# Scaled fp16 projections with rows turned by DMA, and sign products made inside the last attention layer

## The edit

- W and x are scaled, each by a power of two of its own from its norm, ahead of the split, and their parts are fp16. The parts of x are turned by DMA, four row tiles to a group. The keys product has W as its stationary operand, so the keys come out turned.
- In the last attention layer the weight is turned and its signs are made during the first two tiles. VectorE makes the bits of tile t from the centred rows, a DMA turns them, TensorE multiplies them after the mix of tile t+1, ScalarE copies the product to fp16, and it is stored in DRAM.
- The binary layer loads the products in four pieces, between its first four tiles of adj, and starts with the sums.

```diff
...
@@ -201,43 +216,49 @@
...
-        w = sb("w", [P, 2, DC, W2], F32R)
+        w16 = sb("w16", [P, 2, DC, W2], F16)
...
-        x_rows = sb("x_rows", [P, 2, D], F32)
-        x_t = sb("x_t", [P, 2, 2, D], F32R)
-        keys = sb("keys", [P, 2, 2, D], F16)
-        turned_x = ps("turned_x", [P, 2, BANK], F32)
-        p_values = ps("p_values", [P, 2, BANK], F32)
-        p_keys = ps("p_keys", [P, 2, BANK], F32)
-        p_turned_k = ps("p_turned_k", [P, 2, BANK], F32)
...
+        x_rows = sb("x_rows", [P, RING, D], F32)
+        x16 = sb("x16", [P, RING, 2, D], F16)
+        x_t = sb("x_t", [P, 2, 2 * DC, GROUP * P], F16)
+        p_values = ps("p_values", [P, 4, BANK], F32)
+        p_keys = ps("p_keys", [P, DC, BANK], F32)
...
             @block.sync
             def _(sp):
...
+                def turn_x(t):
+                    g, j = group_of(t), t % GROUP
+                    sp.wait_ge(x_lo, t + 1)
+                    if g >= 2:
+                        sp.wait_ge(keys_done, DC * (g - 1))
+                    sp.dma_start_transpose(
+                        x_t[:, g % 2, :, j * P:(j + 1) * P],
+                        x16[:, t % RING].rearrange("p h d -> p (h d)")).then_inc(x_turned[t % RING], 16)
...
+                for t in range(T):
+                    turn_x(t)
+                    if t + RING < T:
+                        load_x(t + RING)
...
             @block.scalar
             def _(act):
...
+                def halve_x(t):
+                    act.wait_ge(x_loaded[t % RING], landed_x(t))
+                    if t >= RING:
+                        act.wait_ge(x_turned[t % RING], landed_x(t - RING))
+                    act.activation(x16[:, t % RING, HI], x_rows[:, t % RING], ACT.Copy,
+                                   scale=scales[:, X_SCALE:X_SCALE + 1]).then_inc(x_hi, 1)
...
+                act.activation(small[:, 4:6], small[:, 2:4], ACT.Sqrt).then_inc(root_ready, 1)
+                act.wait_ge(parts_ready, 1)
+                halve_x(0)
+                for c in range(DC):
+                    act.activation(w16[:, HI, c], w_raw[:, c], ACT.Copy,
+                                   scale=scales[:, W_SCALE:W_SCALE + 1]).then_inc(w_hi, 1)
...
+                for t in range(T):
+                    if t + AHEAD < T:
+                        halve_x(t + AHEAD)
                     act.wait_ge(values_done, t + 1)
...
+                    act.activation(values[:, HI, t], p_values[:, t % 4], ACT.Copy,
+                                   scale=1.0 / TOP).then_inc(values_hi, 1)
+                    g = group_of(t)
+                    if t == members(g)[-1]:
+                        used = len(members(g)) * P
+                        for c in range(DC):
+                            act.wait_ge(keys_done, g * DC + c + 1)
+                            act.activation(keys_t[:, HI, c, g * BANK:g * BANK + used], p_keys[:, c, 0:used], ACT.Copy,
+                                           scale=1.0 / TOP).then_inc(keys_hi, 1)
...
-                chain.link(dve.tensor_tensor(small[:, 5:6], small[:, 0:1], small[:, 1:2], ALU.mult))
-                dve.tensor_scalar(small[:, 2:3], small[:, 5:6], LEAST_BOUND, None, ALU.max).then_inc(bound_ready, 1)
-
+                dve.tensor_scalar(small[:, 2:4], small[:, 0:2], LEAST_BOUND, None, ALU.max).then_inc(bound_ready, 1)
...
+                dve.tensor_tensor(scales[:, W_SCALE:X_SCALE + 1].bitcast(U32),
+                                  small[:, 8:10].bitcast(U32), exponent[:], ALU.bitwise_and).then_inc(parts_ready, 1)
+                dve.wait_ge(parts_ready, 1)
+                halve_x(0)
+                for c in range(DC):
+                    dve.wait_ge(w_hi, c + 1)
+                    dve.scalar_tensor_tensor(out=w16[:, LO, c], in0=w_raw[:, c],
+                                             scalar=scales[:, W_SCALE:W_SCALE + 1], in1=w16[:, HI, c],
+                                             op0=ALU.mult, op1=ALU.subtract).then_inc(w_split, 1)
...
             @block.tensor
             def _(pe):
...
+                def make_values(t):
+                    g, j = group_of(t), t % GROUP
+                    pe.wait_ge(x_turned[t % RING], landed_x(t))
+                    if t >= 4:
+                        pe.wait_ge(values_lo, t - 3)
                     for c in range(DC):
-                        last = pe.transpose(turned_x[:, b, c * P:(c + 1) * P],
-                                            x_rows[:, b, c * P:(c + 1) * P], ident[:])
-                    last.then_inc(x_turned, 1)
-
-                def product(bank, t, b, columns):
...
+                        if t == 0:
+                            pe.wait_ge(w_split, c + 1)
+                        for n, (xh, wh) in enumerate(parts):
+                            last = pe.matmul(p_values[:, t % 4], x_t[:, g % 2, xh * DC + c, j * P:(j + 1) * P],
+                                             w16[:, wh, c, 0:D],
+                                             start=(c == 0 and n == 0), stop=(c == DC - 1 and n == 2))
+                    last.then_inc(values_done, 1)
...
+                def make_keys(g, m):
+                    used = len(members(g)) * P
+                    if g >= 1:
+                        pe.wait_ge(keys_lo, (g - 1) * DC + m + 1)
...
                         for n, (xh, wh) in enumerate(parts):
-                            last = pe.matmul(bank, x_t[:, b, xh, c * P:(c + 1) * P], w[:, wh, c, columns],
+                            last = pe.matmul(p_keys[:, m, 0:used], w16[:, wh, c, D + m * P:D + (m + 1) * P],
+                                             x_t[:, g % 2, xh * DC + c, 0:used],
                                              start=(c == 0 and n == 0), stop=(c == DC - 1 and n == 2))
...
-                def turn_keys(t, b):
...
-                            last = pe.transpose(turned_k[:, b, half, c, :],
-                                                keys[:, b, half, c * P:(c + 1) * P], ident16[:])
...
+                    last.then_inc(keys_done, 1)
...
+                for g in range(G):
+                    for t in members(g):
+                        make_values(t)
+                    for m in range(DC):
+                        make_keys(g, m)
...
+            p_products = ps("p_products", [P, BANK], F32)
+            p_weight = ps("p_weight", [P, BANK], F32)
...
+            signs_t = w_half[:, 0].rearrange("p (c n) -> p c n", n=D)
...
+                def turn_bits(t):
+                    sp.wait_ge(above, t + 1)
+                    if t >= 1:
+                        sp.wait_ge(products_done, t)
+                    sp.dma_start_transpose(bits_t, bits).then_inc(bits_turned, 16)
...
+                def store_products(t):
+                    sp.wait_ge(products_kept, t + 1)
+                    sp.dma_start(products_out[t * P:(t + 1) * P, :],
+                                 product_rows[:, t % 2]).then_inc(products_stored[t % 2], 16)
...
+                        if last_layer:
+                            turn_bits(t - 1)
                         load_x(t)
+                        if last_layer and t >= 3:
+                            store_products(t - 3)
                 store(T - 1)
+                if last_layer:
+                    turn_bits(T - 1)
+                    for t in range(T - 3, T):
+                        store_products(t)
+                    for b in (0, 1):
...
+                def product(t):
+                    if fixed(t) and t == 0:
+                        pe.wait_ge(signs_made, DC)
+                    pe.wait_ge(bits_turned, 16 * (t + 1))
+                    if from_tile(t, 1):
+                        pe.wait_ge(products_kept, t)
+                    for c in range(DC):
+                        last = pe.matmul(p_products[:], bits_t[:, c, :], signs_t[:, c],
+                                         start=(c == 0), stop=(c == DC - 1))
...
...
                 for t, b in row_tiles(pe, T):
+                    if last_layer and fixed(t) and t < 2:
+                        turn_weight(2 * t)
+                        turn_weight(2 * t + 1)
                     if before_end(t, 1, T):
                         scores(t + 1, 1 - b)
                     mix(t, b)
+                    if last_layer and from_tile(t, 1):
+                        product(t - 1)
+                if last_layer:
+                    product(T - 1)
...
+                def keep_product(t, b):
+                    act.wait_ge(products_done, t + 1)
+                    if from_tile(t, 2):
+                        act.wait_ge(products_stored[b], landed(t - 2, b))
+                    act.activation(product_rows[:, b], p_products[:], ACT.Copy).then_inc(products_kept, 1)
...
+                    if last_layer and from_tile(t, 2):
+                        keep_product(t - 2, b)
+                if last_layer:
+                    keep_product(T - 2, T % 2)
+                    keep_product(T - 1, 1 - T % 2)
...
```

(204 more changed lines are left out.)

126 lines of the change are left out of this document (52 added, 74 removed).

## The program it belongs to

```python
# x: 3327 x 512, adj: 3327 x 3327 of 0 and 1, W_stack: 2 x 512 x 1024, weight: 512 x 512, all float32
def gat_layer(x, W, adj):
    Wh, Ws = jnp.split(x @ W, 2, axis=-1)
    a = jax.nn.softmax(Wh @ Ws.T, axis=-1) * adj
    return jax.nn.leaky_relu(a @ Wh + x, 0.01)

def binary(x, adj, weight):
    return jax.nn.relu(adj @ (jnp.maximum(jnp.sign(x), 0.0) @ jnp.sign(weight).T))

y = layernorm(x + gat_layer(gat_layer(x, W_stack[0], adj), W_stack[1], adj))
return layernorm(y + binary(y, adj, weight))
```

## The kernel as it stood

| what | us |
|---|---|
| median of three runs (lowest, highest) | 2389.25 (2388.15, 2390.34) |
| the profiled execution: its own time | 2390.34 |
| the profiled execution: span from first to last instruction | 2388.4 |
| TensorE matmul busy | 2299.5 |
| VectorE busy | 1140.1 |
| ScalarE busy | 555.6 |
| GpSimd busy | 438.8 |
| first values product of the first projection starts | 19.89 |
| the square root for the scale, first projection | 37.40 |
| values product of its second tile starts | 35.75 |
| values product of its fourth tile starts | 51.48 |

### Its profile

The page is one execution under the profiler, slowest core; times in us unless marked ns, Lnnn a source line. Parts: engine busy times, 40 slices in busy tenths (PEclk is TensorE's granted clock), DMA queues, the critical chain, the costliest instruction groups (busy, mean ns, idle before and its releaser), DMA issues. The chain is left out here.

```text
span 2388.4 us, 31435 instructions
## 1 busy us (share of the span) xinstructions
PE 2299.5 (96%) x11212; PEld 1192.9 (50%) x11212; DVE 1140.1 (48%) x2314; ACT 555.6 (23%) x869; POOL 438.8 (18%) x241
## 2 busy tenths in 40 slices
PE   6998899999999999998998999999999999996899
PEld 4885444444444444445885444444444444443344
DVE  3443655655565556654443444433443444434454
ACT  4222212222122212222222212222122212221100
POOL 0000212221122212220000312332233213330000
PEclk9999999999999999999999999999999999997999
DMA  5111755545554455542111877666766677665675
GB/s 182 43 40 48 170 133 141 127 104 120 141 139 105 112 136 141 118 100 62 40 40 53 172 170 178 142 154 149 178 157 148 146 172 170 143 144 132 218 242 185
DMA packets 485371, 316.05 MB, mean 132 GB/s; under 512 B 417936, under 2 KB 418064, under 8 KB 484496
## 3 DMA queue, kind: packets, MB, share of 16 engines
q1 hardware_dynamic: 476592, 279.71, 46.5%
q0 software_dynamic: 1248, 22.15, 5.2%
q10 hardware_dynamic: 7488, 13.63, 1.7%
HBM read 214.89 MB, written 42.60 MB: 108 GB/s over the span
## 5 line engine op out<-in xcount | busy, mean ns | idle before, releaser
L543 PE MATMUL p_scores_a<-keys_t,q_t_a 128*128 128x512 f16 (+1 forms) x4368 | 893.7, 366 | 20.7 <-DVE row_a L618 10.5
L558 PE MATMUL p_out_a<-values,probs_t_a 128*128 128x512 f16 x4056 | 883.6, 379 | 0.0
L598 POOL TENSOR_TENSOR kept_probs_a<-row_a,adj_row_a 128x896 f32<-128x896 f32 x208 | 424.3, 2054 | 1639.1 <-ACT row_a L576 1544.4
L543 PEld LDWEIGHTS p_scores_a<-keys_t,q_t_a 128*128 128x128 f16 x4368 | 429.3, 98 | 487.3 <-issue 12.0
L558 PEld LDWEIGHTS p_out_a<-values,probs_t_a 128*128 128x128 f16 x4056 | 396.9, 98 | 467.9
L576 ACT ACTIVATE row_a<-row_a,shift_a,scales 128x896 f32<-128x896 f32 x208 | 222.2, 1069 | 1099.1 <-DVE shift_a L628 1099.1
L618 DVE TENSOR_SCALAR_CACHE_REDUCE row_a<-p_scores_a 128x512 f32<-128x512 f32 (+1 forms) x364 | 235.3, 652 | 474.5 <-PE p_scores_a L543 468.9
L633 DVE SCALAR_TENSOR_TENSOR row_a<-kept_probs_a,row_a 128x896 f16<-128x896 f32 x208 | 239.6, 1152 | 280.7 <-ACT row_a L585 276.6
L585 ACT ACTIVATE row_a<-kept_probs_a 128x896 f16<-128x896 f32 x208 | 185.8, 893 | 229.5 <-POOL kept_probs_a L598 229.5
L362 PE MATMUL p_values_p<-w_p,x_t_p 128*128 128x512 f32 x624 | 159.9, 405 | 1.2 <-DVE x_t_p L286 1.2
L362 PE MATMUL p_keys_p<-w_p,x_t_p 128*128 128x512 f32 x624 | 157.4, 401 | 0.0
(11 more groups left out here) (86 smaller groups left out, 765.0 us busy)
## 6 DMA issues: line engine op xcount, KB each, us to landing
adj_row_a<-adj_rows SPq DMA_DIRECT2D x104, 448.0 KB, 4.8
adj_row_a<-adj_rows SPq DMA_DIRECT2D x104, 384.0 KB, 4.3
adj_t<-adj_blocks POOLq DMA_DIRECT2D x26, 832.0 KB, 8.8
adj_b<-adj_t SPq DMA_DIRECT2D x26, 832.0 KB, 4.5
x_rows_a<-x_rows SPq DMA_DIRECT2D x52, 256.0 KB, 3.0
x_rows_p<-x_rows SPq DMA_DIRECT2D x26, 256.0 KB, 2.5
rows_p<-x_rows SPq DMA_DIRECT2D x13, 512.0 KB, 5.6
x_mid<-y_rows_a SPq DMA_DIRECT2D x26, 256.0 KB, 2.4
```

The source lines that it names most:

```text
L543: last = pe.matmul(p_scores[:, bank, 0:widths[k]], q_t[:, b, qh, c, :], keys_t[:, kh, c, k * BANK:k * BANK + widths[k]], start=(n == 0), s ...
L558: last = pe.matmul(p_out[:, b], piece[:, ph * blocks[part] + j, :], values[:, vh, k, :], start=(k == 0 and n == 0), stop=(k == T - 1 and n ...
L598: pool.tensor_tensor(kept_probs[:, part % 2, 0:blocks[part] * P], row[:, b, cols], adj_row[:, cols], ALU.mult).then_inc(masked, 1)
```

## Expected

The prediction took TensorE to bound every stage the change touches. Projections were to gain 47 us and the sign products 2 us, together 49 us, giving 2340 us, between 2324 and 2360.

## Measured

Change in run time: -2.3%.

| | before | after |
|---|---|---|
| median, us | 2389.29 | 2333.72 |
| lowest, highest, us | 2388.15, 2390.34 | 2332.42, 2334.82 |
| span of the profiled execution, us | 2388.4 | 2332.3 |
| mean granted clock | 0.982 | 0.983 |

The ratio is 0.9767, with a 95% interval of 0.975 to 0.9784: 55.6 us less.

A forecast was written before the change was run, and what follows sets the result against it.

The forecast's parts named there:

- terms for the projections: Both projections: 68 us back over 52 tiles, 25 us lost at the starts, 4 us back at the ends; 47 us gained.
- two terms of the sign products: Attention and kernel end: products cost 25 us in attention, 65 us at the end become 38; 2 us gained.
- A tile of the projection was to fall from 6.54 to 5.2 us: Projections: 24 fp16 matmuls at 0.218 us make a tile 5.2 us; 68 us back over 52 tiles.
- The DMA was to keep up: Projections: DMA transposes of x, allowed 4.5 us each to land; a larger one had landed in 5.0 us.
- The starts were to take back a part: Projection starts: scale, split and DMA transpose delay the first product; 11 and 14 us charged, 4 us back at the ends.
- way to a slower kernel: Projections: transposes and loads of one queue without overlap, 7.6 us a tile, 55 us lost, about 2460 us; slower: chance 0.05.
- The products were to cost 25 us in attention: Attention, TensorE full: 104 matmuls at 0.218 us cost 23 us, the weight 2 us.
- At the end, 65 us were to turn into 38: Last mix to first sums: about 16 us for the last tile, then products and four tiles of adj, 6.7 MB.

## Review

### Why the prediction was right, and where one step of it missed

The forecast was 2340 us, 49 us less than before; the kernel takes 2333.7 us, 55.6 less. The terms for the projections came true by the mechanism that was forecast; two terms of the sign products came near for other reasons than the forecast's.

The main cause is the projections: their matmuls run in fp16, and TensorE no longer turns x and the keys. With the new projections alone the kernel took 2340.5 us, 49.4 us less than the kernel before; with the sign products moved into attention alone it took 2382.0 us, 7.9 us less.

- **A tile of the projection was to fall from 6.54 to 5.2 us.** This held: 5.18 us. The forecast took the rate of fp16 matmuls from the attention layers (0.218 us) and dropped the transposes of x and the keys from TensorE. With the parts of x and W stored as fp16 and nothing else changed, the kernel took 2364.6 us, 25.3 us less, and a tile 6.07 us. So a third of the gain of a tile (0.47 us) is the data type, and two thirds (0.89 us) are transposes that TensorE no longer makes. With the data type each weight load fell from about 190 ns to between 98 and 100 ns. By the Trainium skill, TensorE: Matmul & The Clock Gate, section "Weight-path perf modes", the fast form of the weight load is on when there are 128 weights and their type is not fp32. The trace agrees with that for the load, if fp32r counts as fp32 there; whether the load is also what spaced the fp32r matmuls at 0.24 us was not tried.
- **The DMA was to keep up.** This held. The forecast's way to a slower kernel was that transposes and loads follow each other without overlap, 7.6 us a tile. It didn't come about: SyncE starts a transpose every 2.6 us inside a group, each lands 3.3 us after its issue in the median (the forecast allowed 4.5), and the tiles are turned up to three ahead. The DMA engines went from 0.13 busy to 0.38 inside the second projection, and the granted clock was 1.00 in both kernels.
- **The starts were to take back a part.** This held. The forecast charged 25 us for them and gave 4 us back at the ends, 21 in all. 52 tiles x 1.36 us are 70.7 us, and the two stretches up to the scores of each attention layer gave 24.3 + 26.5 = 50.8, so 19.9 us were lost. In the second projection the first product starts 14.6 us after the stage's start (1076.32 to 1090.97) instead of 8.4 us: the norms of W, the square root, the split of x and one transpose now stand in a row ahead of it. The forecast had 8 us for this delay; it is 6.3.
- **The products were to cost 25 us in attention, 23 for 104 matmuls and 2 for the weight.** The size held, with some luck in it. That layer took 25.2 us longer, and TensorE had no room (880.7 us busy of 884.9 in that layer before). But only 96 of the 104 matmuls stand in the layer, the other 8 follow the last mix: TensorE is busy there for 22.5 us more. The other 2.7 us are a wait ahead of the scores at the layer's start that grew from 4.2 to 6.8 us, which the forecast didn't have.
- **At the end, 65 us were to turn into 38, with the first sums held up by 6.7 MB of products and adj.** This is the step that missed, in size by little and in its mechanism. From the last mix to the end of the kernel 30.0 us were saved instead of 27. What held the first sums was not the transfers but the flag for the form of the sums: after the barrier 9.2 us until GpSimd had reduced it, then 7.5 us at TensorE's branch. The first piece of the products and the first tile of adj had landed 8.4 us before the first sum. In the kernel before flag and branch were there too, the flag hidden behind the products and the branch in a gap of 7.37 us ahead of the sums. The way to the barrier was shorter, 12.2 us after the last mix where the forecast had 16 for the last tile's work. With the flag made at the start of the last attention layer and all else as in the changed kernel it took 2326.3 us instead of 2333.7, and its first sum came 22.2 us after the last mix instead of 29.4. Only then did the chain of waits go through a transfer, the last piece of the products. That the size came near is luck: the forecast gave the transfers 22 us after the barrier, and they took 21.2 in the changed kernel, but flag, branch and a second gap behind them held the sums for 23.2 us, hardly longer. The forecast had counted bytes and not followed the scalar work that the removed stage had covered.

The forecast's sum was 7 us short because both errors lay on the same side: the projections' starts and ends cost less than it charged, and the tiles gained a little more (3.8 us together), and the end was held less long (3 us).

### What to carry to other kernels

When work moves from a stage of its own into a stage that is already full, count it there at full price (25 us here) and against what its own stage took from end to end. Do not count on the stage's idle time going away with it: between the last mix and the sums TensorE had been idle for 27.1 us, and after the change it was idle for 30.8 (up to the end of the second gap, from which the sums run on). What went was busy time, 38.1 us down to 4.6, of which 22.5 came back in attention. The difference lies in the transposes of the bits, which the DMA makes now (10.9 us of the profile's busy time), and in the 104 products, which took 28.8 us in a stage with a mean granted clock of 0.79 and which attention runs at 0.22 us each. When a stage is removed, look for what had run in its shade, such as a flag, a reduction on GpSimd or a branch: it can be what the next stage waits for, as it was here. And where TensorE is the bound, transposes on it are matmul time like any other; giving them to the DMA paid twice what the faster data type did (0.89 against 0.47 us a tile). Here the rows were turned up to three tiles ahead; less was not tried.

### What the runs showed of the hardware that I had not expected

- A reduction over partitions on GpSimd starts late at the start of a stage when GpSimd spent the stage before on elementwise products. In the binary layer of the kernel after, its input was there at 2156.4 and it started at 2165.29 us; in its second projection the input was there at 1076.6 and it started at 1083.47, 6.8 us later. With the sign products moved alone it was 10.3 us late in the binary layer. In the first projection, with no elementwise product before, it started 0.1 us after its input; in the kernel with the early flag, where it followed another reduction, 0.1 us as well. And where the input came late in the stage nothing is seen of it: in the kernel before the flag's input came 15 us after the binary layer's first instruction, and the reduction started 0.15 us later, though elementwise products had gone before it. The line of the kernel after:

```profile
2165.29 0.38 POOL L898 PARTITION_ALL_REDUCE flag_b<-flag_b  x1 [43.29 <-issue]
```

  By the Trainium skill, GPSIMD Engine Reference, section 2.1 on instruction dispatch, the first call of a freshly loaded function pays a load of its code of about 6 us that no instruction in the profile shows. The order of events here agrees with that; the delay was 6.8 and 8.9 us in the kernel after and 10.3 us with the sign products moved alone. No run varied the order of functions by itself.
- At the start of the binary layer of the kernel after, the DMA engines moved 335 to 441 GB/s by the profile's slices from 2159 to 2177 us, where the kernel before moved 215 GB/s in the mean during its sums over adj; so 215 is what the sums asked for, and no bound. The forecast gave the 6.7 MB 22 us after the barrier; in the kernel with the early flag the last piece of the products had landed 21 us after it, and the first sum had started 10 us after it.
- TensorE stands still for 7 us at the branch ahead of the sums even where the flag was long ready (7.37 us in the kernel before, 6.96 with the new projections alone, less than 1 us of each for the last copy of a product); in the kernel before the first tile of adj had landed 9 us earlier too. After the first four matmuls there is a second gap, of 4.12 us in the changed kernel and 1.93 us with the early flag. The kernel before, the one with the new projections alone and the one with the sign products moved alone have none, and the last has the code of the changed kernel in this layer. The chain of waits names nothing for these gaps. But the profile's DMA queue "instruction" moves a packet of 0.02 MB 2 to 3 us ahead of each start: in the slice 2170 to 2171 for the first sum at 2173.32, in 2176 to 2177 for the restart at 2179.31, in 2232 to 2233 for the first sum of the kernel before at 2235.24. That would fit an engine that waits for its instructions; no run tested it.
